# Attention block of a decoder layer: cross attention's probabilities divided before they are turned, its outputs kept by channel, and a new order of its jobs

## The chip, the cores and the metric

The kernel runs on one core of a Trainium2 chip. The metric is the device time of one execution in microseconds (us), lower is better.

## The reference, cut to what matters

A layer with three parts over x of 16 batches x 512 tokens x 256 channels: a gated long convolution with an MLP, attention, and a low-rank feed-forward part, each followed by a residual sum and a layer norm. The change is in the second. With 16 heads of 16 channels:

```python
q, k, v = heads(x @ Wq + bq), heads(x @ Wk + bk), heads(x @ Wv + bv)
y = softmax(where(causal, q k^T / 4, -inf)) @ v              # 512 x 512 a head
qc = heads(x @ Wcq + bcq)
kc, vc = heads(ctx @ Wck + bck), heads(ctx @ Wcv + bcv)      # 64 context rows a batch
y = y + softmax(qc kc^T / 4) @ vc                            # 512 x 64 a head
out = y @ Wp + bp;  x = layernorm(x + out)
```

## The kernel before, in words

P is 128, T 512 tokens, QT 4 blocks of 128 tokens, KT 2 halves of the channels (8 heads each, HE), CL 64 context rows, NG 4 groups of HG 4 heads. The function `attend` runs one software pipeline over the batches. `over_steps` goes through b = -2 .. 15; each step walks a table of 44 slots, `SLOTS`, and every engine walks the same table in order, with semaphores between them. There is no scheduler: the table and the order in which each engine's `step` calls its pieces are the order of the work. A step does at the same time

- the self attention of batch b (`back`): in slot u < 40 PE forms unit u of the turned scores in `ps_w` (L1392), ACT takes exp of it into `pt` (L1516), POOL cuts the diagonal (L1606), and two slots after the last unit of a chunk PE multiplies with the values into `ps_o` (`outputs`, L1408); ACT copies `ps_o` to `so` (L1499), PE turns it (L1416), and DVE's `divide` takes the reciprocal of the sum, multiplies and adds the result to `y` (L1704, L1706, L1710);
- the row maxima of batch b+1: one tile of 128 x 512 scores in a slot into one of two banks `ps_s` (PE, L1380, L1381), reduced by DVE (L1743, called here "the maximum of the slot"). PE's `wait(pe, maxed, NS * b + s - 1)` lets it start tile s only when the maximum of tile s-2 has been taken;
- `jobs` named in the table, which share three banks `ps_j` in turn; each waits for the job three places before it on its bank to be cleared. Class `lead` is for batch b+2 (t, q, k: x turned, queries and keys in three bf16 parts), `front` for b+1 (c, kc, s, w, o, r, v, vc, n), `tail` for b-1 (y, p: the output projection, residual, layer norm).

Cross attention is in the front jobs. s0 to s7 (half k of the heads, block qt of tokens): PE forms the scores of 128 tokens x (8 heads x 64 rows) (L125 to L127 on `km_hi`), DVE takes the maximum of each head (L1666) and subtracts it into `sd` (L1669). w0 to w7 (one pair of heads each): PE turns four blocks of `sd` (L1346), ACT takes exp into `ptc` (L1480). o0 to o3 (four heads each): PE multiplies two pairs with `valc`, whose 64 columns hold two heads, each of 32 columns: 16 channels, a column of ones for the sum, padding (L1352); ACT copies to `sc` (L1483). r0 to r3: PE turns that back to tokens (L1357), DVE takes the reciprocal (L1677) and multiplies into `y` (L1679). In the tail, y0 and y1 turn `y` to channels (L1361), ACT and DVE split it in a high and a low part (L1487, L1683), p0 and p1 project.

DVE's order in a slot is: the slot's jobs, `divide` where one is due, the maximum of the slot. ACT's: exp of the unit, jobs, middle parts of q and k, the copy to `so`, layer norm pieces. POOL's: the cut, low parts, `context_keys`, `ln_root`.

## Time and profile before

| | |
|---|---|
| median of 3 runs | 2197.38 us (2192.62 to 2197.82) |
| the profiled execution | 2197.36 us, its span 2195.6 us |
| granted TensorE clock, mean of the span | 0.965 |
| busy share of the span | PE 90%, PE weight loads 61%, DVE 67%, ACT 56%, POOL 40% |

Attention stands between about 780 and 1975 us of the span; before it are the convolution and the gated MLP, behind it the feed-forward part. The chain that ended last is followed back only into the feed-forward part, so attention has to be read from waits, from windows of one step, and from the timeline. In the timeline a start is exact; a duration of DVE or ACT overlaps the next instruction of the same engine by some 0.1 us, so what an instruction costs its engine is the distance from its start to the next start while the engine is never idle.

### The profile page before, as it was taken

How to read it: one execution, taken by the hardware profiler on the slowest of the kernel's cores; microseconds unless marked ns; L12 is line 12 of the kernel's file. 1: busy time of each engine (PE TensorE's matmuls, PEld its weight loads, DVE VectorE, ACT ScalarE, POOL GpSimd, SP SyncE). 2: the span in 40 equal slices, each digit the busy share in tenths (PEclk: the TensorE clock that was granted, in tenths of full speed). 3: DMA queues.
4: the chain of work that ended last, by engine and by line, in shares of the span. 5: the costliest groups of instructions: out<-in, count | busy, mean ns of one | idle time of the engine just before them, and what ended most of it. 6: DMA issues, size and time to landing. Idle time of an engine off the chain costs nothing. (4 is left out here: it accounts for less than half of the span.)

```text
span 2195.6 us, 39396 instructions
## 1 busy us (share of the span) xinstructions
PE 1985.4 (90%) x12897; PEld 1348.4 (61%) x12960; DVE 1468.2 (67%) x2652; ACT 1222.3 (56%) x2425; POOL 883.2 (40%) x1336
## 2 busy tenths in 40 slices
PE   6786949999999868999999999999999999968997
PEld 4665337888888755566566665566655665535554
DVE  6898634555555427777778777777777787724776
ACT  6775535555555423665656656565656556645554
POOL 3443615555555431334333434344333433332222
PEclk9999969999999979999999999999999999978999
DMA  3343121211122244343443344342443334112221
GB/s 116 123 149 125 44 77 68 77 68 69 67 73 76 78 106 91 77 106 72 104 105 85 79 93 103 92 103 64 109 103 80 90 81 94 43 39 66 78 87 66
DMA packets 104787, 188.10 MB, mean 86 GB/s; under 512 B 27961, under 2 KB 78137, under 8 KB 98489
## 3 DMA queue, kind: packets, MB, share of 16 engines
q1 hardware_dynamic: 104632, 186.13, 31.7%
q8 instruction: 86, 1.41, 0.3%
q14 instruction: 69, 0.56, 0.1%
HBM read 110.23 MB, written 58.79 MB: 77 GB/s over the span
## 5 line engine op out<-in xcount | busy, mean ns | idle before, releaser
L1516 ACT ACTIVATE at_pt<-at_ps_w 128x512 f32<-128x512 f32 x640 | 377.8, 598 | 232.8 <-PE at_ps_w L1392 232.7
L1743 DVE TENSOR_REDUCE at_mneg<-at_ps_s 128x1 f32<-128x384 f32 (+3 forms) x704 | 437.3, 636 | 94.9 <-PE at_ps_s L1381 87.3
L1606 POOL TENSOR_SCALAR_AFFINE_SELECT at_pt<-at_pt 128x256 f32<-128x256 f32 (+1 forms) x640 | 233.5, 368 | 576.3 <-ACT at_pt L1516 573.8
L1380 PE MATMUL at_ps_s<-at_ks,at_qs 96*128 96x128 bf16 (+3 forms) x1024 | 259.4, 306 | 25.0 <-DVE at_mneg L1743 22.7
L1392 PE MATMUL at_ps_w<-at_qs,at_ks 97*128 97x512 bf16 (+3 forms) x1024 | 244.3, 301 | 9.0 <-ACT at_pt L1516 5.0
L1380 PEld LDWEIGHTS at_ps_s<-at_ks,at_qs 96*128 96x128 bf16 x1024 | 86.2, 99 | 215.1 <-DVE at_mneg L1743 140.5
L895 POOL TENSOR_TENSOR ml_m_lo<-ml_m,ml_m_hi 128x512 fp32r<-128x512 f32 x80 | 115.9, 1450 | 181.0 <-ACT ml_m_hi L801 180.7
L1408 PE MATMUL at_ps_o<-at_pt,at_val 128*32 128x512 f32 (+3 forms) x2048 | 169.1, 449 | 9.7 <-POOL at_pt L1606 9.5
L1381 PE MATMUL at_ps_s<-at_mask,at_ident 128*128 128x128 bf16 (+1 forms) x641 | 149.4, 233 | 0.0
L834 ACT ACTIVATE ml_gl<-ml_ps_g 128x512 f32<-128x512 f32 x96 | 56.7, 591 | 153.8 <-PE ml_ps_u L127 150.0
L1392 PEld LDWEIGHTS at_ps_w<-at_qs,at_ks 97*128 97x128 bf16 x1024 | 88.3, 98 | 62.9 <-ACT at_pt L1516 14.8
L1559 POOL TENSOR_TENSOR at_parts<-at_rest,at_parts 128x512 bf16<-128x512 f32 x64 | 74.4, 1163 | 130.4 <-ACT at_parts L1493 130.4
L125 PE MATMUL ml_ps_o<-gw_wd,ml_m_hi 128*128 128x256 f32 x320 | 91.8, 287 | 12.8 <-POOL ml_rest L900 7.0
L1022 DVE TENSOR_TENSOR ml_m<-ml_gl,ml_ps_u 128x512 f32<-128x512 f32 x80 | 54.7, 683 | 72.7 <-POOL ml_rest L900 42.0
L381 ACT ACTIVATE pj_zc<-pj_ps_z,pj_tb,pj_tap 128x512 f32<-128x512 f32 x96 | 74.5, 780 | 47.0 <-PE pj_ps_z L127 46.9
L1666 DVE TENSOR_REDUCE at_mcneg<-at_ps_j 128x8 f32<-128x512 f32 x128 | 87.7, 685 | 17.3 <-PE at_ps_j L127 17.2
L1911 ACT ACTIVATE ff_hid<-ff_ps_h,fw_bias 128x512 f32<-128x512 f32 x128 | 79.3, 687 | 35.5 <-PE ff_ps_h L1843 34.2
L1669 DVE TENSOR_TENSOR at_sd<-at_ps_j,at_mcneg 128x512 f32<-128x512 f32 x128 | 88.6, 692 | 13.5 <-DVE at_mcneg L1666 0.5
L1002 DVE TENSOR_TENSOR ml_r<-ml_ps_o,ml_xy 128x1024 f32<-128x1024 f32 x16 | 19.6, 1225 | 116.3 <-PE ml_ps_o L943 116.3
L125 PE MATMUL at_ps_j<-at_x_hi,ea_w_hi 128*128 128x512 f32 x192 | 90.8, 473 | 6.7 <-DVE at_rest L1647 5.2
L125 PE MATMUL pj_ps_z<-pj_x_hi,pj_w_hi 128*128 128x512 f32 x192 | 80.2, 418 | 15.2 <-DVE pj_x_lo L483 15.2
L1408 PEld LDWEIGHTS at_ps_o<-at_pt,at_val 128*32 128x32 f32 x2048 | 51.9, 111 | 66.3 <-issue 44.3
(255 smaller groups left out, 5582.3 us busy)
## 6 DMA issues: line engine op xcount, KB each, us to landing
parts_d<-at_parts SPq DMA_DIRECT2D x64, 384.0 KB, 2.5
at_ks<-parts_d SPq DMA_DIRECT2D x192, 128.0 KB, 7.8
at_qs<-parts_d SPq DMA_DIRECT2D x32, 384.0 KB, 5.7
pj_xin<-in_x SPq DMA_DIRECT2D x16, 512.0 KB, 5.3
gate_d<-pj_zc SPq DMA_DIRECT2D x16, 512.0 KB, 2.7
xv_all<-pj_turned_xv SPq DMA_DIRECT2D x16, 512.0 KB, 4.2
ml_turned_y<-xv_all SPq DMA_DIRECT2D x16, 512.0 KB, 3.4
ml_x<-gate_d SPq DMA_DIRECT2D x16, 512.0 KB, 4.3
```

The lines of the kernel that those rows point to most:

```text
L125: pe.matmul(out, lh, rh, start=first and k == 0, stop=False)
L895: pool.tensor_tensor(m_lo[slot(k, par)][:], m[k % 2][:], m_hi[slot(k, par)][:].bitcast(F32), ALU.subtract).then_inc(m_low, 1)
L1380: pe.matmul(out[:, i, :], qs[par][0:ROWS, h, toks], ks[par][0:ROWS, h, 0:(qt + 1) * P], start=i == 0, stop=False)
L1381: pe.matmul(out[:, :, toks], ident16[:], mask16[:, 0:count, :], start=False, stop=True).then_inc(scored, 1)
L1392: mm = pe.matmul(bank[:, at0:at0 + T - kt * P], ks[par][:, h, kt * P:(kt + 1) * P], qs[par][:, h, kt * P:T], start=True, stop=True)
L1408: mm = pe.matmul(ps_o[j * VW:(j + 1) * VW, kt * P:T], val[par][:, kt, g * HG + j, :], pt[unit % RING][:, at0:at0 + T - kt * P], start=kt = ...
L1516: act.activation(pt[u % RING][:], ps_w[u % 2][:], ACT.Exp, scale=SCALE).then_inc(exped, 1)
L1606: pool.affine_select(out=diag, in_=diag, compare_op=ALU.is_ge, fill=0.0, base=0, pattern=pattern, channel_multiplier=-1).then_inc(cut, 1)
L1666: dve.tensor_reduce(top, scored_c, AX_X, ALU.max, negate=True).then_inc(mc_set, 1)
L1669: dve.tensor_tensor(sd[qt][:].rearrange("p (e s) -> p e s", s=CL), scored_c, top.unsqueeze(2).to_broadcast([P, HE, CL]), ALU.add).then_inc ...
L1743: dve.tensor_reduce(mneg[:, g, h0 % HG:h0 % HG + count, qt], view_score(ps_s[s % 2], qt, count), AX_X, ALU.max, negate=True).then_inc(maxe ...
L1911: act.activation(hid[k % RING][:], ps_h[k % RING][:], ACT.Gelu_apprx_tanh, bias=bias1[:, k:k + 1]).then_inc(gelu_done, 1)
```

## The change

- The probabilities of cross attention are finished by tokens, ahead of the turn: ACT takes exp of `sd` in place one slot behind the job s (`cross_exp`), DVE sums each head's 64 columns and takes the reciprocal two slots behind it (`cross_share`), POOL multiplies (`cross_scale`, two slots behind in its own order). PE waits for four of these before w0 and w4. ACT only copies what PE turned.
- `valc` has no column of ones: two heads are 32 columns, so o0 and o1 take four pairs each (two jobs in place of four), with four products on four strips of the array, and leave the output by channel. ACT copies it to `yc`. The jobs r are gone.
- `divide` writes self attention's part to `y` and adds nothing. In the tail DVE adds the turned `y` to `yc`, ACT makes the high part of the sum, POOL the low part (`output_low`).
- The table of slots is new: w0 to w3 move from slots 18, 21, 22, 23 to 21 to 24; vc from 20 to 18; s4 from 24 to 25; s6 and s7 from 29 and 31 to 28 and 29; o0, o1 stand in 26 and 38.
- Outside attention: 4 memsets and selects fewer at the start of `attend`, and the semaphores of the convolution are cleared at the end of SP's queue in `mlp`.

```diff
@@ -1062,8 +1065,8 @@
 LAG = 2
...
-SLOTS = """c0 c1 kc v0,n3 v1 t0 t1 y0 y1 q0 s0 k0 s1 p0 s2 p1 s3,n0 q1 w0 k1 vc w1 w2 w3,o0 n1,s4 r0 o1 s5 r1
-           s6 - s7 - - w4 w5 w6,o2 w7 r2,o3 n2 r3 - - -""".split()
...
+SLOTS = """c0 c1 kc v0,n3 v1 t0 t1 y0 y1 q0 s0 k0 s1 p0 s2 p1 s3,n0 q1 vc k1 - w0 w1 w2 n1,w3 s4 o0 s5
+           s6 s7 - - - - w4 w5 w6 w7 o1 n2 - - - -""".split()
...
-        valc = n.sb("valc", [P, HE, 2, VW])
+        valc = n.sb("valc", [P, HE, 2, HD])
...
-        sc = n.sb("sc", [P, T])
-        rden, rdenc = n.sb("rden", [P, QT, HG]), n.sb("rdenc", [P, QT, HG])
-        y = [n.sb(f"y{i}", [P, QT, H, HD]) for i in range(2)]
-        ys = n.sb("ys", [P, QT, HG, HD])
+        shares = [n.sb(f"shares{i}", [P, HE]) for i in range(2)]
+        rden = n.sb("rden", [P, QT, HG])
+        y = n.sb("y", [P, QT, H, HD])
+        yc = [n.sb(f"yc{i}", [P, KT, T]) for i in range(2)]
...
+
+            names = SLOTS[u - later] if u >= later else []
+            return [j for j in names if j[0] == "s" and shown(j, b)]
 
         def before(job, b):
...
@@ -1341,27 +1351,23 @@
                     mm = pe.transpose(bank[0:H, 0:P], mneg[:, i].rearrange("p h q -> p (h q)"), ident[:])
                 elif kind == "w":
                     k, own = i // QT, slice(i % QT * P, (i % QT + 1) * P)
-                    cleared([f"s{QT * k + q}" for q in range(QT)], name, b)
+                    pe.wait_ge(cross_scaled, KT * QT * b + QT * (k + 1))
                     for q in range(QT):
                         mm = pe.transpose(bank[:, q * P:(q + 1) * P], sd[q][:, own], ident[:])
                 elif kind == "o":
-                    cleared([f"w{2 * i}", f"w{2 * i + 1}"], name, b)
+                    cleared([f"w{QT * i + a}" for a in range(QT)], name, b)
                     if i == 0:
                         pe.wait_ge(*clear("vc", b))
-                    for a in range(2):
-                        mm = pe.matmul(bank[a * 2 * VW:(a + 1) * 2 * VW, :], valc[:, 2 * i + a].rearrange("p a v -> p (a v)"),
-                                       ptc[:, (2 * i + a) % (HE // 2), :], start=True, stop=True)
-                elif kind == "r":
-                    cleared([f"o{i}"], name, b)
-                    for q in range(QT):
-                        mm = pe.transpose(bank[:, q * P:(q + 1) * P], sc[:, q * P:(q + 1) * P], ident[:])
+                    for a in range(QT):
+                        mm = pe.matmul(bank[a * 2 * HD:(a + 1) * 2 * HD, :], valc[:, QT * i + a].rearrange("p a v -> p (a v)"),
+                                       ptc[:, a, :], start=True, stop=True)
                 elif kind == "y":
-                    pe.wait_ge(y_added, NG * (b + 1))
+                    pe.wait_ge(y_set, NG * (b + 1))
                     for q in range(QT):
                         mm = pe.transpose(bank[:, q * P:(q + 1) * P],
-                                          y[npar][:, q].rearrange("p h d -> p (h d)")[:, i * P:(i + 1) * P], ident[:])
+                                          y[:, q].rearrange("p h d -> p (h d)")[:, i * P:(i + 1) * P], ident[:])
                 elif kind == "p":
-                    cleared(["y0", "y1"], name, b)
+                    pe.wait_ge(y_low, 2 * (b + 1))
                     for q in (2 * i, 2 * i + 1):
                         mm = products3(pe, bank[:, (q % 2) * D:(q % 2 + 1) * D], pairs(yt_hi, yt_lo, slice(q * P, (q + 1) * P)),
                                        pairs(w_hi[4], w_lo[4], slice(0, D)))
...
                 if kind == "t":
                     if i == 0:
@@ -1475,16 +1481,22 @@
                     wait(act, max_placed[i], 16 * b)
                     act.activation(mrow[:, i, :], bank[0:H, 0:P], ACT.Copy).then_inc(clear(name, b)[0], 1)
                 elif kind == "w":
-                    if i % 2 == 0:
-                        wait(act, front_ready, at(f"o{i // 2 - 2}", b) if i >= HE // 2 else at(f"o{i // 2 + 2}", b - 1))
-                    act.activation(ptc[:, i % (HE // 2), :], bank[:], ACT.Exp, scale=SCALE).then_inc(clear(name, b)[0], 1)
+                    if i % QT == 0:
+                        wait(act, front_ready, at("o0", b) if i else at("o1", b - 1))
+                    act.activation(ptc[:, i % QT, :], bank[:], ACT.Copy).then_inc(clear(name, b)[0], 1)
                 elif kind == "o":
-                    wait(act, front_ready, at(f"r{i - 1}", b) if i >= 1 else at("r3", b - 1))
-                    act.activation(sc[:], bank[:], ACT.Copy).then_inc(clear(name, b)[0], 1)
+                    wait(act, y_low, 2 * (b - 2) + i + 1)
+                    act.activation(yc[npar][:, i, :], bank[:], ACT.Copy).then_inc(clear(name, b)[0], 1)
                 elif kind == "y":
+                    act.wait_ge(*clear(name, b))
                     if i == 0:
                         wait(act, tail_ready, at("p1", b - 1))
-                    act.activation(yt_hi[:, i, :], bank[:], ACT.Copy).then_inc(y_high, 1)
+                    act.activation(yt_hi[:, i, :], yc[npar][:, i, :], ACT.Copy).then_inc(y_high, 1)
+
+            def cross_exp(name, b):
+                act.wait_ge(*clear(name, b))
+                qt = int(name[1]) % QT
+                act.activation(sd[qt][:], sd[qt][:], ACT.Exp, scale=SCALE).then_inc(cross_exped, 1)
 
             def middle(name, b):
 
@@ -1515,10 +1527,12 @@
                         wait(act, summed, NCH * b + CHUNK_OF[early] + 1 if early >= 0 else NCH * (b - 1) + CHUNK_OF[early + NU] + 1)
                         act.activation(pt[u % RING][:], ps_w[u % 2][:], ACT.Exp, scale=SCALE).then_inc(exped, 1)
                     for name in jobs:
-                        job(name, of_batch(name, b))
+                        job(name, of_batch(name, b), 1 - par)
                     for name in jobs:
                         if name[0] in "qk" and name != "kc":
                             middle(name, b + 2)
+                    for name in crossed(b, u, 1):
+                        cross_exp(name, b + 1)
                     if is_last(b) and u in FEED_SLOTS:
                         feed_high(FEED_SLOTS.index(u))
                     if back(b) and u - LAG in LAST_UNIT[1::2]:
...
@@ -1583,6 +1593,19 @@
                 pool.tensor_tensor(lnr[:], lnv[:], mhalf[:], ALU.pow).then_inc(lnr_set, 1)
                 pool.wait_ge(lnr_set, 2 * b + 1)
                 pool.tensor_tensor(shift, shift, lnr[:], ALU.mult).then_inc(lnr_set, 1)
+
+            def cross_scale(name, b):
+                number = KT * QT * b + int(name[1])
+                pool.wait_ge(cross_shared, number + 1)
+                qt = int(name[1]) % QT
+                scores = sd[qt][:].rearrange("p (e s) -> p e s", s=CL)
+                pool.tensor_tensor(scores, scores, shares[int(name[1]) % 2][:].unsqueeze(2).to_broadcast([P, HE, CL]),
+                                   ALU.mult).then_inc(cross_scaled, 1)
+
+            def output_low(name, b, npar):
+                i = int(name[1])
+                pool.wait_ge(y_high, 2 * b + i + 1)
+                pool.tensor_tensor(yt_lo[:, i, :], yc[npar][:, i, :], yt_hi[:, i, :].bitcast(F32), ALU.subtract).then_inc(y_low, 1)
 
             def residual(b):
                 pool.wait_ge(res_loaded, 16 * (b + 1))
...
                         if name[0] in "qk" and name != "kc":
                             low_part(name, b + 2)
+                        if name[0] == "y":
+                            output_low(name, b - 1, 1 - par)
+                    for name in crossed(b, u, 2):
+                        cross_scale(name, b + 1)
...
@@ -1663,24 +1692,16 @@
                     scored_c = bank[:].rearrange("p (e s) -> p e s", s=CL)
                     top = mcneg[:, qt, k * HE:(k + 1) * HE]
                     dve.wait_ge(front_ready, at(name, b))
+                    wait(dve, cross_shared, KT * QT * (b - 1) + i + 1)
                     dve.tensor_reduce(top, scored_c, AX_X, ALU.max, negate=True).then_inc(mc_set, 1)
                     wait(dve, front_ready, at("w3", b) if k else at("w7", b - 1))
                     dve.wait_ge(mc_set, KT * QT * b + i + 1)
                     dve.tensor_tensor(sd[qt][:].rearrange("p (e s) -> p e s", s=CL), scored_c,
                                       top.unsqueeze(2).to_broadcast([P, HE, CL]), ALU.add).then_inc(done, 1)
-                elif kind == "r":
-                    dve.wait_ge(front_ready, at(name, b))
-                    src = bank[:].rearrange("p (q h v) -> p q h v", h=HG, v=VW)
-                    if i == 0:
-                        wait(dve, tail_ready, at("y1", b - 2))
-                    wait(dve, *(clear(f"r{i - 1}", b) if i else clear("r3", b - 1)))
-                    dve.reciprocal(rdenc[:], src[:, :, :, HD]).then_inc(rdenc_set, 1)
-                    dve.wait_ge(rdenc_set, NG * b + i + 1)
-                    dve.tensor_tensor(y[npar][:, :, i * HG:(i + 1) * HG, :], src[:, :, :, 0:HD],
-                                      rdenc[:].unsqueeze(3).to_broadcast([P, QT, HG, HD]), ALU.mult).then_inc(done, 1)
                 elif kind == "y":
-                    dve.wait_ge(y_high, 2 * b + i + 1)
-                    dve.tensor_tensor(yt_lo[:, i, :], bank[:], yt_hi[:, i, :].bitcast(F32), ALU.subtract).then_inc(done, 1)
+                    dve.wait_ge(tail_ready, at(name, b))
+                    dve.wait_ge(*clear("o%d" % i, b))
+                    dve.tensor_tensor(yc[npar][:, i, :], bank[:], yc[npar][:, i, :], ALU.add).then_inc(done, 1)
                 elif kind == "p":
                     dve.wait_ge(tail_ready, at(name, b))
                     dve.wait_ge(xb_set, b + 1)
...
@@ -1697,17 +1718,26 @@
                             settle(dve, dve_settled)
                             dve.bn_aggr(mv[:, q, :], bn[:, q, :]).then_inc(aggr, 1)
 
-            def divide(b, par, g):
+            def cross_share(name, b):
+                i = int(name[1])
+                number = KT * QT * b + i
+                dve.wait_ge(cross_exped, number + 1)
+                sums = mcneg[:, i % QT, i // QT * HE:(i // QT + 1) * HE]
+                dve.tensor_reduce(sums, sd[i % QT][:].rearrange("p (e s) -> p e s", s=CL), AX_X, ALU.add).then_inc(cross_summed, 1)
+                dve.wait_ge(cross_summed, number + 1)
+                wait(dve, cross_scaled, number - 1)
+                dve.reciprocal(shares[i % 2][:], sums).then_inc(cross_shared, 1)
+
+            def divide(b, g):
                 dve.wait_ge(out_turned, NG * b + g + 1)
                 src = ps_o[:].rearrange("p (q h v) -> p q h v", h=HG, v=VW)
-                wait(dve, y_added, NG * b + g)
+                wait(dve, y_set, NG * b + g)
+                if g == 0:
+                    wait(dve, tail_ready, at("y1", b - 1))
                 dve.reciprocal(rden[:], src[:, :, :, HD]).then_inc(rden_set, 1)
                 dve.wait_ge(rden_set, NG * b + g + 1)
-                dve.tensor_tensor(ys[:], src[:, :, :, 0:HD], rden[:].unsqueeze(3).to_broadcast([P, QT, HG, HD]),
-                                  ALU.mult).then_inc(y_set, 1)
-                dve.wait_ge(y_set, NG * b + g + 1)
-                own = y[par][:, :, g * HG:(g + 1) * HG, :]
-                dve.tensor_tensor(own, own, ys[:], ALU.add).then_inc(y_added, 1)
+                dve.tensor_tensor(y[:, :, g * HG:(g + 1) * HG, :], src[:, :, :, 0:HD],
+                                  rden[:].unsqueeze(3).to_broadcast([P, QT, HG, HD]), ALU.mult).then_inc(y_set, 1)
 
             def feed_low(k):
                 dve.wait_ge(fw.w_high, k + 1)
@@ -1730,8 +1760,10 @@
                         if name[0] == "n" or name[0] in "wo" or name == "kc":
                             continue
                         job(name, of_batch(name, b), 1 - par)
+                    for name in crossed(b, u, 2):
+                        cross_share(name, b + 1)
                     if back(b) and u - 2 * LAG in LAST_UNIT[1::2]:
-                        divide(b, par, LAST_UNIT[1::2].index(u - 2 * LAG))
+                        divide(b, LAST_UNIT[1::2].index(u - 2 * LAG))
                     if is_last(b) and u - 2 in FEED_SLOTS:
                         feed_low(FEED_SLOTS.index(u - 2))
```

DVE's queue in a full step, before: from the maximum of slot 25 to that of slot 33. `at_mcneg<-at_ps_j` with `at_sd` is a job s, `at_mneg` the maximum of a slot, `at_rdenc` with `at_y` a job r.

```order
L1666 TENSOR_REDUCE at_mcneg<-at_ps_j 128x8
L1669 TENSOR_TENSOR at_sd<-at_ps_j,at_mcneg 128x512
L1743 TENSOR_REDUCE at_mneg<-at_ps_s 128x1
L1677 RECIPROCAL at_rdenc<-at_ps_j 128x16
L1679 TENSOR_TENSOR at_y<-at_ps_j,at_rdenc 128x4x64
L1743 TENSOR_REDUCE at_mneg<-at_ps_s 128x1
L1666 TENSOR_REDUCE at_mcneg<-at_ps_j 128x8
L1669 TENSOR_TENSOR at_sd<-at_ps_j,at_mcneg 128x512
L1743 TENSOR_REDUCE at_mneg<-at_ps_s 128x1 x2
L1666 TENSOR_REDUCE at_mcneg<-at_ps_j 128x8
L1669 TENSOR_TENSOR at_sd<-at_ps_j,at_mcneg 128x512
L1743 TENSOR_REDUCE at_mneg<-at_ps_s 128x1 x2
```

These are s5, r1, s6 and s7 with the maxima of slots 27 to 32. The same place in the changed kernel, behind s5:

```order
L1726 TENSOR_REDUCE at_mcneg<-at_sd 128x8
L1729 RECIPROCAL at_shares<-at_mcneg 128x8
L1775 TENSOR_REDUCE at_mneg<-at_ps_s 128x1
L1696 TENSOR_REDUCE at_mcneg<-at_ps_j 128x8
L1699 TENSOR_TENSOR at_sd<-at_ps_j,at_mcneg 128x512
L1775 TENSOR_REDUCE at_mneg<-at_ps_s 128x1
L1696 TENSOR_REDUCE at_mcneg<-at_ps_j 128x8
L1699 TENSOR_TENSOR at_sd<-at_ps_j,at_mcneg 128x512
L1726 TENSOR_REDUCE at_mcneg<-at_sd 128x8
L1729 RECIPROCAL at_shares<-at_mcneg 128x8
L1775 TENSOR_REDUCE at_mneg<-at_ps_s 128x1
```

Here the pair `at_mcneg<-at_sd` and `at_shares` is one `cross_share`: those of s4 and s5 stand here, with s6 and s7 between them, and those of s6 and s7 follow ahead of the maxima of slots 30 and 31. Four of them have come in among the maxima of slots 27 to 31, and the job r of that place is gone.

## Rows read from the trace of the kernel before

**Rows 1.** The page: busy time of each engine over the span.
```profile
PE 1985.4 (90%) x12897; PEld 1348.4 (61%) x12960; DVE 1468.2 (67%) x2652; ACT 1222.3 (56%) x2425; POOL 883.2 (40%) x1336
```

**Rows 2.** One line of ACT, once a step: first and last start.
```profile
L1464 ACT ACTIVATE at_kc_hi<-at_kc x16: 311/311/312, 806.7 to 1853.9; 128x128 fp32r<-128x128 f32 x16
```

**Rows 3.** Windows of one full step: us, busy PE, PEld, DVE, ACT, POOL, clock, DMA.
```profile
1291.35:1361.53 70.18, 67.82 (x512) 43.31 (x515) 54.30 (x107) 42.11 (x82) 27.30 (x54) 1.00 0.39 90
```

**Rows 4.** Who waited for whom in that step: total us, times, longest.
```profile
PEld at_ps_s L1380 <- DVE at_mneg L1743: 8.1, 15, 0.8
...
PE at_ps_s L1380 <- DVE at_mneg L1743: 0.7, 2, 0.4
PE at_ps_j L125 <- ACT at_ptc L1480: 0.7, 1, 0.7
```

**Rows 5.** Timeline of PE: start, us, what; slots 25 and 26.
```profile
1331.18 0.61 PE L1357 MATMUL at_ps_j<-ea_ident,at_sc 128*128 128x128 f32 x4
1331.72 1.07 PE L1408 MATMUL at_ps_o<-at_pt,at_val 128*32 128x512 f32 x8
1332.72 0.34 PE L1380 MATMUL at_ps_s<-at_ks,at_qs 96*128 96x384 bf16 x1
...
1333.26 1.08 PE L1352 MATMUL at_ps_j<-at_ptc,at_valc 128*64 128x512 f32 x4
1334.27 0.34 PE L1380 MATMUL at_ps_s<-at_ks,at_qs 96*128 96x384 bf16 x1
```

**Rows 6.** Timeline of DVE, slots 12 and 13.
```profile
1308.15 0.69 DVE L1666 TENSOR_REDUCE at_mcneg<-at_ps_j 128x8 f32<-128x512 f32 x1 [0.23 <-PE at_ps_j L127]
1308.95 0.69 DVE L1669 TENSOR_TENSOR at_sd<-at_ps_j,at_mcneg 128x512 f32<-128x512 f32 x1
1309.56 0.68 DVE L1743 TENSOR_REDUCE at_mneg<-at_ps_s 128x2 f32<-128x512 f32 x1
1310.16 0.68 DVE L1688 TENSOR_TENSOR at_r<-at_ps_j,at_r 128x512 f32<-128x512 f32 x1
...
1311.04 0.42 DVE L1706 TENSOR_TENSOR at_ys<-at_ps_o,at_rden 128x256 f32<-128x256 f32 x1
1311.49 0.42 DVE L1710 TENSOR_TENSOR at_y<-at_y,at_ys 128x256 f32<-128x256 f32 x1
1311.84 0.69 DVE L1743 TENSOR_REDUCE at_mneg<-at_ps_s 128x2 f32<-128x512 f32 x1
```

**Rows 7.** Timeline of DVE: the maxima of slots 17, 18; a vc; s5 and a job r.
```profile
1319.68 1.14 DVE L1743 TENSOR_REDUCE at_mneg<-at_ps_s 128x1 f32<-128x384 f32 x2
...
1323.77 0.60 DVE L1641 TENSOR_TENSOR at_valc<-at_ps_j,ea_brow 64x128 f32<-64x128 f32 x2
...
1335.67 0.69 DVE L1666 TENSOR_REDUCE at_mcneg<-at_ps_j 128x8 f32<-128x512 f32 x1 [0.41 <-PE at_ps_j L127]
...
1337.54 0.25 DVE L1677 RECIPROCAL at_rdenc<-at_ps_j 128x16 f32<-128x16 f32 x1
...
1338.17 0.55 DVE L1743 TENSOR_REDUCE at_mneg<-at_ps_s 128x1 f32<-128x384 f32 x1
```

**Rows 8.** Timeline of PE: scores of slot 20, start of 27, scores of 33, start of 34.
```profile
1322.10 0.38 PE L1380 MATMUL at_ps_s<-at_ks,at_qs 96*128 96x512 bf16 x1
...
1334.51 0.38 PE L1392 MATMUL at_ps_w<-at_qs,at_ks 97*128 97x384 bf16 x2
...
1343.35 0.40 PE L1380 MATMUL at_ps_s<-at_ks,at_qs 96*128 96x128 bf16 x4 [0.26 <-DVE at_mneg L1743]
1343.81 0.38 PE L1392 MATMUL at_ps_w<-at_qs,at_ks 97*128 97x384 bf16 x2
```

**Rows 9.** Windows in the step b = -1, which has no self attention; columns as in rows 3.
```profile
840.00:860.00 20.00, 14.08 (x83) 7.42 (x86) 17.54 (x34) 3.88 (x7) 1.16 (x1) 0.99 0.58 107
```

**Rows 10.** Groups of POOL by line: forms, count, busy, mean ns.
```profile
L1573 POOL TENSOR_TENSOR at_km_lo<-at_kc_lo,ea_heads 128x512 fp32r<-128x512 f32 x32 | 33.4, 1046 | 0.0
L895 POOL TENSOR_TENSOR ml_m_lo<-ml_m,ml_m_hi 128x512 fp32r<-128x512 f32 x80 | 115.9, 1450 | 181.0 <-ACT ml_m_hi L801 180.7
```

41 lines of the change are left out of this document (23 added, 18 removed).

## The prediction

> **What bounds the kernel now.** The page comes first [rows 1]: PE is busy 90% of the span and DVE 67%. The shares are means over three different parts, so one full step of attention is read next. A line that runs once a step starts at 806.7 and last at 1853.9, 15 steps on [rows 2]: 69.8 us a step, some 1047 us in all. In one step of 70.18 us PE is busy 67.8 at full clock, DVE 54.3, ACT 42.1, POOL 27.3 [rows 3]. The other engines have air on average, and PE hardly waits: 0.7 us for a maximum, 0.7 for a copy of ACT, little else [rows 4]. So in the mean PE sets the pace. But its weight loads are held for maxima of DVE for 8.1 us in 15 pieces [rows 4]: the two run shoulder to shoulder for stretches. Where DVE has more to do than PE, PE waits, whatever the mean: in the step without self attention a window shows DVE 17.54 of 20 us busy and PE 14.08 [rows 9]. PE can be only two tiles ahead of DVE's maxima, and nothing that DVE can do later or has left over earlier helps a crowded stretch. That is the point from which I read this change.
>
> **PE's part.** Removed are four jobs r: one costs PE 0.54 us, from its start to the next piece's [rows 5]; without a product behind it some 0.1 less, so about 2.0 a step. Four jobs o of 1.01 us each [rows 5] become two with four products on four strips. The nearest row is the self attention's first product, of the same shape (four of 32 columns over 512): from 1331.72 to 1332.72, 1.00 us [rows 5]. So o costs 2.0 in place of 4.0 a step. The other bound is that the strips overlap no better than today's two (2.0 us a job, nothing saved); I take the row of the same shape. PE loses 4.0 us a step. If PE's sum were all that counts, that would be the gain.
>
> **DVE's part.** Prices are distances of starts in a busy stretch [rows 6]. A reduction with a dependent follower takes 0.80 (1308.15 to 1308.95), a job s 1.41, a maximum of 512 columns 0.60 (1309.56 to 1310.16), of 384 0.13 less by its duration [rows 7]. The add that divide loses is 0.35 (1311.49 to 1311.84), a job r 0.63 (1337.54 to 1338.17) [rows 7]. One cross_share is a reduction of 128x512 with a dependent reciprocal: 0.80, and for the reciprocal 0.17 (0.25 in duration, less the 0.08 by which others' durations overlap: 0.68 against 0.60). Together **0.97 us**; bounds: 0.85 were there no gap between the two, 1.05 with the reciprocal at its whole duration. Eight are 7.8 us a step; r gives back 2.5, the adds 1.4. The sum is +3.9, and DVE would be busy 58 of a step, which by itself decides nothing. The new reduction reads SBUF, not PSUM. The two rows that differ in just this cost the same: the add from SBUF and the multiplication from PSUM both take 0.42 [rows 6]. The Trainium skill, VectorE: DVE Perf Modes, section on the TRN2 errata, gives VectorE a fixed 58 cycles for SBUF and 120 for PSUM, which would make each share 0.065 us cheaper and the whole 8 us faster than I say; the rows show no such difference, so I don't take it.
>
> **The crowded stretches.** *Slots 10 to 20.* Here DVE hardly idles already. Its maxima of slots 17 and 18 end at 1320.82 [rows 7]. The change puts in ahead of that point four shares (3.88) and vc, which comes from slot 20 (0.6), and takes out one add (0.35): +4.1, so they end near 1325.0. PE's scores of slot 20 need the maximum of slot 18. They began at 1322.10 [rows 8]; now they can't before 1325.0. **+2.9 us.**
>
> *Slots 27 to 33.* DVE starts s5 at 1335.67 [rows 7]. Three jobs s (4.23), one r (0.63), two short and three long maxima (0.94 and 1.80) are 7.6 and end at 1343.27. PE's scores of slot 33, which need the maximum of slot 31, start at 1343.35 after a wait for just that [rows 8]. So the stretch from PE's slot 27 (1334.51) to 34 (1343.81), 9.30 us [rows 8], is already set by DVE. The change puts four shares in and one r out ahead of the same maximum: 3.88 - 0.63 = **+3.25 us**. That PE has a job r less here is worth nothing.
>
> *Slots 21 to 26.* PE sets the pace: r0 (-0.54) and one o of two (-1.1 with the gap before it) go, w0 comes in (+0.45, a job w by the same distance as a turn without product): **-1.2**. The wait of 0.7 for ACT's copies stays, as the four w and the four layer norm pieces still meet there.
>
> *Slots 34 to 9.* PE sets the pace: r2 and r3 (-1.0) and one o (-1.1) go. o1 now follows w7 with only one tile's scores and one unit between, and ACT's copy of w7 is due some 0.5 later: **-1.6**.
>
> A step: 2.9 + 3.25 - 1.2 - 1.6 = +3.3 us. Steps b = 0 to 14 have it all: 15 x 3.3 = **+50**. In step -1 DVE is the limit throughout [rows 9] and gets 7.8 more and 2.5 less: +5.3 at most, nothing at least; I take **+4**. At the end the low part of the projection's input goes over DVE, ACT and POOL instead of ACT and DVE: POOL's 1.05 to 1.45 [rows 10] and a hand-over more, less one add: **+1.5**. Sum: +55 on the profiled execution's 2197.4, which is the median of the runs too: **2252 us**.
>
> **Costed at nothing.** ACT gets eight exp and loses two copies, some 4 of the 28 us that it has free in a step [rows 3]; its exp of a job s stands one slot ahead of the share that waits for it, and is done when DVE comes there. POOL gets eight multiplications of the form of L1573, 1.05 each, and two low parts: +11 of 43 free us [rows 3, 10]. The multiplication of s3 must be done before PE's w0. DVE hands its sum over near 1324.3, POOL is done near 1325.5, and PE, held by the maximum of slot 18, comes to w0 at 1325.5: even. Were PE not held, this would be its next wait, 1 to 1.5 us. The cuts behind a multiplication on POOL are needed two slots later. The memsets at the start and the cleared semaphores of SP wait for nothing that PE needs.
>
> **The rivals.** *PE stays the bound (faster).* DVE's air of 16 us a step [rows 3] would have to take up the shares. Then each step is 4.0 shorter, 16 x 4.0 less 1.5 at the end: 2197 - 62 = 2135 us. It decides from the point where a share costs 3.3/8 = 0.41 less than my 0.97, that is below 0.56; a single reduction with no reciprocal already costs 0.60. The Trainium skill, Perfetto Trace Analysis, section Identifying Performance Opportunities, says that improving the most-contended engine is what improves a kernel; by it this case is the likeliest. Against it speaks the wait at slot 33. Chance 0.10.
>
> *Only one of the two stretches is exposed.* PE may have more slack in slots 10 to 20 than I see, since it hardly waits there today, or DVE may catch up within slots 19 and 20. Without the +2.9: 0.4 x 15 + 5.5 = 2209; without the +3.25, about 2204; if the one that falls away also uncovers PE's saving there, 2180 to 2195. Chance 0.17, of which 0.08 below 2191.
>
> *The chain over four engines is slower than its pieces, or the strips don't overlap.* If POOL takes 1.45 a piece, w0 and w4 wait 0.4 longer: 15 x 0.8 = +12, 2264. If a job o costs 2.0, it falls where PE sets the pace: 15 x 2 = +30, 2282. Both: 2294. Chance 0.13.
>
> **How the numbers follow.** The forecast, 2252 with a range of its own from 2225 to 2275 (a share at 0.85 is 15 less, at 1.05 10 more, step -1 gives 4 less or 1 more, and a few us for what I read by eye), has 0.60. The range from 2175 to 2280 leaves out the first rival (0.10) and the top of the third (0.06). A measurement of this kernel tells 0.3%, some 6.6 us, from no change. Faster by more: 0.10 + 0.08 = 0.18. Within: 0.05, the middle of the second rival. Slower: 0.77.
>
> **What would show it.** In a step of the changed kernel: a period near 73.5 us; PE waiting for `at_mneg` by 5 us or more, at slots 17 to 20 and 29 to 33; DVE without a gap there; a job o of four products at 1.0 us; `at_shares` 0.8 after the start of its reduction; w0 and w4 waiting for POOL by less than 1 us. I am wrong if the period is under 70, if PE's longest waits are for POOL or ACT, or if DVE shows gaps inside slots 27 to 31.

## The result, and the profile after

| | before | change |
|---|---|---|
| median | 2196.03 us (2192.62 to 2197.82, 4 runs) | 2275.17 us (2271.19 to 2276.71, 4 runs) |
| ratio to before, 95% interval | | 1.0359 (1.0345 to 1.0372) |
| profiled span, mean granted clock | 2195.6 us, 0.965 | 2275.0 us, 0.952 |

The change makes the kernel 79 us slower. PE has less to do over the whole span, 1966.1 us against 1985.4 [rows 1], and DVE has 33 us more, 1501.2 against 1468.2. The page of the changed kernel, busy time of each engine:

```profile
PE 1966.1 (86%) x12704; PEld 1320.2 (58%) x12704; DVE 1501.2 (66%) x2716; ACT 1272.4 (56%) x2521; POOL 1044.7 (46%) x1494
```

DVE's share of the span even fell, from 67 to 66%, because the span grew more than its work. Read by shares alone, no engine looks fuller than before but POOL. So the time has to be looked for stretch by stretch. The line that runs once a step, and a window of one full step (columns: stretch, us, busy PE, PEld, DVE, ACT, POOL, clock, DMA share, GB/s).

```profile
L1470 ACT ACTIVATE at_kc_hi<-at_kc x16: 310/311/312, 808.9 to 1922.7; 128x128 fp32r<-128x128 f32 x16
```

```profile
1547.30:1622.39 75.09, 66.50 (x500) 41.46 (x500) 56.25 (x111) 45.15 (x87) 37.41 (x65) 0.98 0.38 87
```

A step takes 75.1 us in place of 70.18 [rows 3]. PE works in 66.5 of them and stands 8.6, where it stood 2.4. Who is waited for in this step (total us, times, longest):

```profile
PEld at_ps_s L1386 <- DVE at_mneg L1775: 11.5, 14, 1.5
...
PE at_ps_s L1386 <- DVE at_mneg L1775: 5.1, 8, 1.2
...
PE at_ps_j L1356 <- POOL at_sd L1602: 1.4, 1, 1.4
```

In rows 4 PE stood 0.7 us for DVE's maxima. Now it is 5.1, and there is a wait for POOL that was not there. Both have a place. First slots 27 to 33, the timeline of DVE from s5 on (start, us, what). From 1594.46 to beyond 1604 DVE has no gap over the 0.03 us between a sum and the reciprocal that needs it.

```profile
1594.46 0.69 DVE L1696 TENSOR_REDUCE at_mcneg<-at_ps_j 128x8 f32<-128x512 f32 x1 [0.41 <-PE at_ps_j L127]
1595.26 0.69 DVE L1699 TENSOR_TENSOR at_sd<-at_ps_j,at_mcneg 128x512 f32<-128x512 f32 x1
1595.87 0.68 DVE L1726 TENSOR_REDUCE at_mcneg<-at_sd 128x8 f32<-128x512 f32 x1
1596.58 0.20 DVE L1729 RECIPROCAL at_shares<-at_mcneg 128x8 f32<-128x8 f32 x1
1596.70 0.51 DVE L1775 TENSOR_REDUCE at_mneg<-at_ps_s 128x1 f32<-128x384 f32 x1
...
1603.14 0.68 DVE L1726 TENSOR_REDUCE at_mcneg<-at_sd 128x8 f32<-128x512 f32 x1
1603.85 0.20 DVE L1729 RECIPROCAL at_shares<-at_mcneg 128x8 f32<-128x8 f32 x1
1603.97 0.64 DVE L1775 TENSOR_REDUCE at_mneg<-at_ps_s 128x1 f32<-128x512 f32 x1
```

And PE in the same stretch, which waits for one maximum after another:

```profile
1597.26 0.39 PE L1386 MATMUL at_ps_s<-at_ks,at_qs 96*128 96x512 bf16 x1 [0.50 <-DVE at_mneg L1775]
1599.12 0.39 PE L1386 MATMUL at_ps_s<-at_ks,at_qs 96*128 96x512 bf16 x1 [1.19 <-DVE at_mneg L1775]
...
1603.29 0.39 PE L1386 MATMUL at_ps_s<-at_ks,at_qs 96*128 96x512 bf16 x1 [0.72 <-DVE at_mneg L1775]
```

The second place is w0, at the end of the crowded slots 10 to 20. The timeline of PE:

```profile
1579.98 0.39 PE L1386 MATMUL at_ps_s<-at_ks,at_qs 96*128 96x512 bf16 x1 [0.73 <-DVE at_mneg L1775]
...
1582.04 1.09 PE L1356 MATMUL at_ps_j<-ea_ident,at_sd 128*128 128x128 f32 x4 [1.39 <-POOL at_sd L1602]
1583.06 2.56 PE L1414 MATMUL at_ps_o<-at_pt,at_val 128*32 128x384 f32 x24
```

POOL's own timeline says why the multiplication of s3 is late. DVE had handed its sum over at about 1579.2. POOL works its queue in order, and ahead of this multiplication there stood still the rest of a cut, the low part of q1 and another cut; the inverse square root of the layer norm (`ln_root`, whose L1593 takes 1.02) had just run in front of them. The multiplication starts 1.6 us after the hand-over:

```profile
1577.74 1.02 POOL L1593 TENSOR_TENSOR at_lnr<-at_lnv,at_mhalf 128x4 f32<-128x4 f32 x1
...
1578.99 0.41 POOL L1629 TENSOR_SCALAR_AFFINE_SELECT at_pt<-at_pt 128x256 f32<-128x256 f32 x1
1579.37 1.16 POOL L1569 TENSOR_TENSOR at_parts<-at_rest,at_parts 128x512 bf16<-128x512 f32 x1
1580.47 0.41 POOL L1629 TENSOR_SCALAR_AFFINE_SELECT at_pt<-at_pt 128x256 f32<-128x256 f32 x1
1580.85 1.05 POOL L1602 TENSOR_TENSOR at_sd<-at_sd,at_shares 128x512 f32<-128x512 f32 x1
```

After this wait the time lost is more than the wait. Windows of three us around it: the granted clock is 0.81 and then 0.63 of the full one, that is, part of the time at the 1.2 GHz level. In that time four turns take 1.09 us in place of 0.60, and 24 products 2.56 in place of 1.50.

```profile
1577.00:1580.00 3.00, 2.20 (x12) 1.14 (x11) 2.66 (x8) 2.70 (x5) 2.67 (x7) 1.00 0.00 0
1580.00:1583.00 3.00, 1.61 (x7) 0.91 (x7) 1.78 (x3) 2.38 (x5) 3.00 (x5) 0.81 0.38 131
1583.00:1586.00 3.00, 3.00 (x28) 1.31 (x28) 0.00 (x0) 1.07 (x3) 0.87 (x3) 0.63 0.40 132
1586.00:1589.00 3.00, 3.00 (x28) 2.62 (x27) 2.12 (x5) 3.00 (x7) 0.41 (x2) 1.00 0.02 5
```

Each of the steps 1 to 13 of the change has such a stretch at the lower clock; the kernel before has none in steps 0 to 13. Over the whole of attention, from the starts of L1464 before and L1470 after: the first is 2.2 us later (808.9 against 806.7), step -1 is 1.3 longer, step 0 2.5, step 1 6.3, the twelve steps 2 to 13 take 899.2 against 842.7, 4.7 more each. Step 14 is 8.8 longer, step 15 with its tail 2.3, and the feed-forward part is unchanged within a us. That is 2.2 + 1.3 + 2.5 + 6.3 + 56.5 + 8.8 + 2.3 = 79.9, against spans that differ by 79.4.

### The profile page after: what moved, and what is told of

It is laid out like the page before. It is cut to its first block and busy times, and to the rows that moved or that the text cites. A ratio compares the mean times of both kernels' runs of the same rounds, so it can differ in the third digit from the quotient of the medians.

```text
span 2275.0 us, 39293 instructions
## 1 busy us (share of the span) xinstructions
PE 1966.1 (86%) x12704; PEld 1320.2 (58%) x12704; DVE 1501.2 (66%) x2716; ACT 1272.4 (56%) x2521; POOL 1044.7 (46%) x1494
## 5 line engine op out<-in xcount | busy, mean ns | idle before, releaser
L1528 ACT ACTIVATE at_pt<-at_ps_w 128x512 f32<-128x512 f32 x640 | 373.1, 593 | 161.6 <-PE at_ps_w L1398 159.6
L1629 POOL TENSOR_SCALAR_AFFINE_SELECT at_pt<-at_pt 128x256 f32<-128x256 f32 (+1 forms) x640 | 228.5, 364 | 367.4 <-ACT at_pt L1528 364.8
L1602 POOL TENSOR_TENSOR at_sd<-at_sd,at_shares 128x512 f32<-128x512 f32 x128 | 133.6, 1044 | 193.8 <-DVE at_shares L1729 190.9
L1414 PE MATMUL at_ps_o<-at_pt,at_val 128*32 128x512 f32 (+3 forms) x2048 | 183.0, 482 | 16.5 <-POOL at_pt L1629 16.3
L1387 PE MATMUL at_ps_s<-at_mask,at_ident 128*128 128x128 bf16 (+2 forms) x704 | 174.8, 248 | 0.0
L1499 ACT ACTIVATE at_sd<-at_sd 128x512 f32<-128x512 f32 x128 | 80.1, 626 | 75.4 <-DVE at_sd L1699 75.4
L1414 PEld LDWEIGHTS at_ps_o<-at_pt,at_val 128*32 128x32 f32 x2048 | 56.8, 120 | 84.2 <-issue 50.1
L1356 PE MATMUL at_ps_j<-ea_ident,at_sd 128*128 128x128 f32 x512 | 84.8, 292 | 18.4 <-POOL at_sd L1602 18.4
```

Of the source, the lines that this page charges most:

```text
L1356: mm = pe.transpose(bank[:, q * P:(q + 1) * P], sd[q][:, own], ident[:])
L1387: pe.matmul(out[:, :, toks], ident16[:], mask16[:, 0:count, :], start=False, stop=True).then_inc(scored, 1)
L1414: mm = pe.matmul(ps_o[j * VW:(j + 1) * VW, kt * P:T], val[par][:, kt, g * HG + j, :], pt[unit % RING][:, at0:at0 + T - kt * P], start=kt = ...
L1528: act.activation(pt[u % RING][:], ps_w[u % 2][:], ACT.Exp, scale=SCALE).then_inc(exped, 1)
L1602: pool.tensor_tensor(scores, scores, shares[int(name[1]) % 2][:].unsqueeze(2).to_broadcast([P, HE, CL]), ALU.mult).then_inc(cross_scaled, 1)
L1629: pool.affine_select(out=diag, in_=diag, compare_op=ALU.is_ge, fill=0.0, base=0, pattern=pattern, channel_multiplier=-1).then_inc(cut, 1)
```

## The experiments

Two theories stood from the start. **Place:** DVE's new sums are dear because they stand in stretches that DVE sets; PE's saving is real but lies elsewhere. **POOL:** what costs is the new hand-over ahead of w0, by POOL's queue and by the clock behind the wait. Beside them a rival to both: what costs is not the arithmetic but the new table of slots. Twelve kernels were run, in the order in which the questions came. Three of them leave out a part of the division: pe_alone all of it, no_sum the sum, no_scale the multiplication.

| run | median us | ratio to before, 95% | a step |
|---|---|---|---|
| the change | 2275.2 | 1.0359 (1.0345 to 1.0372) | 75.1 |
| pe_alone | 2147.8 | 0.9787 (0.9759 to 0.9815) | 67.1 |
| no_sum | 2212.5 | 1.0082 (1.0053 to 1.0111) | 71.3 |
| double_sum | 2366.3 | 1.0783 (1.0752 to 1.0814) | 81.9 |
| no_scale | 2247.9 | 1.0243 (1.0213 to 1.0273) | 72.6 or 74.2 |
| ln_later | 2273.4 | 1.0340 (1.0319 to 1.0361) | 75.1 |
| spread | 2241.7 | 1.0199 (1.0182 to 1.0216) | 71.0 or 73.0 |
| move_p1 | 2216.9 | 1.0089 (1.0069 to 1.0110) | 70.5 |
| evened | 2177.0 | 0.9904 (0.9886 to 0.9922) | 67.4 to 70.0 |
| old_p1 | 2177.6 | 0.9910 (0.9895 to 0.9924) | 68.9 |
| old_evened | 2160.7 | 0.9834 (0.9820 to 0.9848) | 67.8 |
| order_b | 2186.4 | 0.9949 (0.9932 to 0.9966) | 67.9 to 70.9 |
| order_c | 2246.2 | 1.0238 (1.0209 to 1.0266) | 71.4 to 74.8 |

The last four stand beside 9 and 11 runs of the kernel before with medians of 2196.5 and 2197.1, the first four beside 3 with 2195.1, those between beside 7 with 2196.9. A step is the distance of two starts of the line that runs once a step (L1470 in the change), in steps 2 to 13; where one number stands, it is that of the window shown, and most of these steps are within half a us of it.

Step -1 differs as well, and not in the same way: it takes 67.8 us before, 69.2 in the change, 62.6 in pe_alone, 72.2 in evened, 75.5 in move_p1, 75.7 in order_c, 76.4 in order_b and 82.2 in spread. A time of the whole kernel is therefore not 15 times the step.

### PE's part alone

```diff
-                    pe.wait_ge(cross_scaled, KT * QT * b + QT * (k + 1))
+                    cleared([f"s{QT * k + q}" for q in range(QT)], name, b)
...
-                    act.activation(ptc[:, i % QT, :], bank[:], ACT.Copy).then_inc(clear(name, b)[0], 1)
+                    act.activation(ptc[:, i % QT, :], bank[:], ACT.Exp, scale=SCALE).then_inc(clear(name, b)[0], 1)
...
-                    for name in crossed(b, u, 1):
-                        cross_exp(name, b + 1)
...
-                    for name in crossed(b, u, 2):
-                        cross_scale(name, b + 1)
...
-                    wait(dve, cross_shared, KT * QT * (b - 1) + i + 1)
...
-                    for name in crossed(b, u, 2):
-                        cross_share(name, b + 1)
```

> The changed kernel without its work by tokens: no exp of sd in place, no cross_share, no cross_scale; ACT takes exp of what PE turned, as before. The probabilities of cross attention are not divided by their sum. Theory (DVE's crowded stretches cost the time, PE's own saving is real): the step is PE's again, 70.2 - 4.0 = about 66.2 us, so 2196 - 62 = 2134 us, and PE waits for maxima by under 1.5 us a step. Rival (PE's saving is not what it looks: the four strips or the new order give it back): 2170 us or more.

Measured: 2147.76 us. It is 14 us above what was expected, and far under the rival's 2170. The window of one step of pe_alone, and PE's waits for the maxima in it:

```profile
1468.27:1535.37 67.10, 64.67 (x500) 40.74 (x500) 50.46 (x95) 40.71 (x80) 29.47 (x57) 1.00 0.41 96
```

```profile
PE at_ps_s L1386 <- DVE at_mneg L1768: 1.1, 1, 1.1
```

PE works 64.67 us in place of 67.82 [rows 3] and the step is 3.1 shorter. PE's saving is real, 3.15 a step, somewhat less than the 4.0 of the prediction, and all of it reaches the step when DVE is not loaded. So the table of slots is not what costs by itself: this run has the change's table, and its steps 0 to 13 are at full clock. What costs is the division by tokens in this table: ACT's exp in place, DVE's sums, POOL's multiplications and their hand-overs, 2275 - 2148 = 127 us together. The old arithmetic in the change's table was not run.

### The sum left out, and the sum twice

```diff
-                dve.tensor_reduce(sums, sd[i % QT][:].rearrange("p (e s) -> p e s", s=CL), AX_X, ALU.add).then_inc(cross_summed, 1)
-                dve.wait_ge(cross_summed, number + 1)
```

> The changed kernel without the reduction of cross_share; the reciprocal is taken of what stands in mcneg, so the division is by a wrong number. DVE loses 0.72 us eight times a step, all other engines keep their work and their chain. Theory (DVE's crowd): PE's waits for maxima go from 5.1 to about 1 us a step, the third share of the first half comes earlier and so does POOL, the step goes from 75.1 to 69 or 70, 2275 - 15 x 5.5 = 2190 us. Rival (the chain ACT, DVE, POOL, PE and POOL's queue cost the time): the step keeps 73 or more, 2245 us.

```diff
...
                 dve.wait_ge(cross_exped, number + 1)
+                wait(dve, cross_spare, number)
...
+                dve.tensor_reduce(spare[:], sd[i % QT][:].rearrange("p (e s) -> p e s", s=CL), AX_X, ALU.add).then_inc(cross_spare, 1)
```

> The changed kernel with the reduction of cross_share done twice (once into a spare tile). DVE gets 0.72 us eight times a step. Theory (the crowded stretches are DVE's, each microsecond there is one of the step): 75.1 + 5.8 = 81 us a step, 2275 + 16 x 5.8 = 2368 us. Rival (DVE's 19 us of air in a step take up a part): under 2320 us.

Measured: 2212.46 and 2366.31 us. One step of no_sum, with PE's two main waits, then of double_sum:

```profile
1366.50:1437.80 71.30, 65.99 (x502) 41.80 (x500) 51.06 (x102) 45.43 (x88) 37.24 (x64) 0.98 0.39 91
```

```profile
PE at_ps_j L1356 <- POOL at_sd L1602: 2.8, 2, 2.1
PE at_ps_s L1386 <- DVE at_mneg L1773: 1.1, 1, 1.1
```

```profile
1529.61:1611.53 81.92, 69.85 (x500) 42.79 (x500) 61.07 (x119) 45.20 (x88) 37.30 (x65) 0.94 0.33 79
```

```profile
PE at_ps_s L1387 <- DVE at_mneg L1778: 9.2, 9, 1.3
```

Eight sums more are 4.8 us of DVE's work (56.25 to 61.07) and make this step 6.8 longer, a step of 2 to 13 in the mean 6.0 (80.9 against 74.9). Eight fewer take 5.2 off DVE and 3.8 off the step. DVE is idle 19 of 75 us in a step of the change and its busy share is 75%, and yet each us put on it at these places comes out as more than one us of time. The excess in double_sum has a place: the clock is 0.94 and PE is busy 69.85 with the same 500 groups that take 66.50 in the change. Taking sums away gives less back than that, since POOL's wait then stands free: 2.8 us, and the step stays at 71.3 where 69 to 70 was expected. no_sum ended 22 us above its expectation of 2190. The place theory is borne out, and with it a second limit behind it.

### POOL's multiplication left out

```diff
-                    pe.wait_ge(cross_scaled, KT * QT * b + QT * (k + 1))
+                    pe.wait_ge(cross_shared, KT * QT * b + QT * (k + 1))
...
-                    for name in crossed(b, u, 2):
-                        cross_scale(name, b + 1)
...
-                wait(dve, cross_scaled, number - 1)
```

> The changed kernel without POOL's multiplication (cross_scale); PE's w0 and w4 wait for DVE's reciprocal instead. Cross attention is not divided by its sums. Theory (w0 waits 1.4 us for POOL, whose queue holds ln_root and a low part between the third and the fourth multiplication, and after that wait PE runs some 3.5 us at a granted clock of half): the wait and the slow piece go, clock 1.00 throughout the step, 75.1 - 2.9 = 72.2 us, 2275 - 43 = 2232 us, while PE's waits for maxima stay at 5 us. Rival (PE was late anyway, the wait turns into one for a maximum): 2265 us or more.

Measured: 2247.88 us. One step, and PE's waits for the maxima:

```profile
1604.49:1677.09 72.60, 65.33 (x500) 40.75 (x500) 56.25 (x111) 44.94 (x88) 29.69 (x57) 1.00 0.38 91
```

```profile
PE at_ps_s L1386 <- DVE at_mneg L1772: 5.1, 8, 1.2
```

The waits for maxima are those of the change to a tenth, 5.1 in 8 pieces; the wait for POOL is gone, and in this step the clock is 1.00. The step is 2.5 shorter: 1.4 of wait and 1.2 of PE's busy time (66.50 to 65.33).

Not every step is like that. Four of the steps 2 to 13 take 74.2 and again have a stretch at the lower clock, in another place: it begins at 1365.4, behind the stands for maxima of slots 29 to 33, and four turns there take 1.06. The next step has the same stands, and its clock stays at 1.00. So DVE's waits too can be followed by the lower clock. The steps 2 to 13 are 1.7 us shorter in the mean than in the change, and the kernel 27 us, not the 43 that were expected. Two costs, then: PE's 5.1 us a step of waiting for DVE, and about 2 for POOL's hand-over with the clock behind it, 2.5 where the clock stays full.

### The layer norm's root two slots later

Can POOL's part be had by order alone?

```diff
-                    if u == P1_SLOT + 1 and shown("p1", b):
+                    if u == P1_SLOT + 3 and shown("p1", b):
                         ln_root(b - 1)
```

> The changed kernel with one thing moved: POOL's ln_root stands two slots later, behind the multiplication of s3 and not ahead of it. Theory (POOL's queue between the third and the fourth multiplication makes w0 wait 1.4 us, and the slow clock follows from that wait): 1.85 us of ln_root leave the way, w0 waits under 0.3, clock 1.00, 72.5 us a step, 2236 us. Rival (ACT's layer norm pieces, which stand in slots 19 to 22, now wait for ln_root and hold the exp of the units behind them, so the wait only changes its name): 74 us a step or more, 2258 us.

Measured: 2273.37 us, so nothing. The timeline of PE in a step of ln_later: w0 is no longer held, but what stands behind it is.

```profile
1578.60 0.62 PE L1356 MATMUL at_ps_j<-ea_ident,at_sd 128*128 128x128 f32 x4
...
1580.79 2.79 PE L1414 MATMUL at_ps_o<-at_pt,at_val 128*32 128x384 f32 x24 [1.57 <-POOL at_pt L1629]
```

The root now sits in front of POOL's cut for the next outputs, and the wait of 1.39 for the multiplication has become one of 1.57 for the cut, again with the lower clock after it (2.79 for the 24 products). The wait changed its name and nothing else. The rival named for this run held in its number, by another way than it said: ACT did wait 1.06 us for the root, but what held PE was the cut in POOL's own queue.

### The jobs s spread, and one job moved

```diff
-SLOTS = """c0 c1 kc v0,n3 v1 t0 t1 y0 y1 q0 s0 k0 s1 p0 s2 p1 s3,n0 q1 vc k1 - w0 w1 w2 n1,w3 s4 o0 s5
-           s6 s7 - - - - w4 w5 w6 w7 o1 n2 - - - -""".split()
+SLOTS = """c0 c1 kc v0,n3 v1 t0 t1 y0 y1 q0 s0 k0 s1 p0 s2 p1 n0 q1 s3 k1 vc - - w0 w1,n1 w2 w3 s4
+           o0 s5 - s6 - s7 - - - w4 w5,n2 w6 w7 o1 - -""".split()
```

> The changed kernel with its jobs thinned out: s3 in 18, w0 to w3 in 23 to 26, s4 to s7 in 27, 29, 31, 33, w4 to w7 in 37 to 40, o1 in 41. Theory: the second stretch has its shares two slots apart and DVE's excess over PE falls from 3 to some 1.5 us; w0 comes late enough for POOL, so its wait and the slow clock go; the first stretch keeps its crowd. 72 us a step, 2228 us. Rival (DVE's sum over the step counts, not its place): 75 us, 2272 us.

```diff
-SLOTS = """c0 c1 kc v0,n3 v1 t0 t1 y0 y1 q0 s0 k0 s1 p0 s2 p1 s3,n0 q1 vc k1 - w0 w1 w2 n1,w3 s4 o0 s5
+SLOTS = """c0 c1 kc v0,n3 v1 t0 t1 y0 y1 q0 s0 k0 s1 p0 s2 - s3,n0 q1 vc k1 p1 w0 w1 w2 n1,w3 s4 o0 s5
```

> The changed kernel with p1 alone moved, from slot 15 to slot 20. With it go 2.4 us of DVE (residual add, layer norm statistics) and 1.4 of PE out of the first crowded stretch, and ln_root on POOL behind the multiplication of s3. Theory: the stretch from slot 10 to 21 is 1 us shorter, w0's wait for POOL and the slow clock go (-2.9): 71.3 us a step, 2218 us, with the second stretch as it was (11.8 us from slot 27 to 34). Rival as for spread: no change, 2272 us.

Measured: 2241.66 and 2216.92 us. One step of spread with PE's waits, then of move_p1:

```profile
1530.38:1601.37 70.99, 64.98 (x496) 42.08 (x500) 56.38 (x111) 45.01 (x87) 37.48 (x65) 0.98 0.41 93
```

```profile
PE at_ps_o L1414 <- issue: 2.1, 1, 2.1
PE at_ps_s L1386 <- DVE at_mneg L1775: 1.9, 3, 1.0
```

```profile
1584.10:1654.64 70.54, 64.39 (x496) 40.81 (x500) 56.16 (x111) 44.98 (x88) 37.47 (x65) 1.00 0.40 93
```

DVE has the same 56.2 us in both as in the change. Spread brings the waits for maxima from 5.1 to 1.9; other waits came up in their place, one of 2.1 us that the trace does not explain among them. Its steps 2 to 13 take 71.7 in the mean, as the 72 that were expected. That it ended 14 us above its 2228 lies in step -1, 13.0 us longer than in the change: there PE waits 8.9 us for the load of x (`ea_xin<-x_d`), against 4.4, and has a mean clock of 0.75, against 0.83. move_p1 touches a single job: p1, whose additions and statistics DVE has to do, leaves slot 15, among the crowded ones, for the empty slot 20. A step falls from 75.1 to 70.5 and the time by 58 us, three quarters of what the change had cost. Slots 10 to 20 take 20.75 in place of 22.65 and slots 21 to 26 take 10.36 in place of 13.02, while slots 27 to 33 stay at 11.83, as was expected. The wait for POOL is gone too, since p1 pulls `ln_root` with it; so this run moves both of the change's costs in slots 10 to 26 and does not divide them. The time came out at its 2218 with a step 0.8 shorter than expected and a step -1 6.3 longer than in the change.

### The same work evened out, and the control on the old arithmetic

```diff
...
+SLOTS = """c0 c1 kc v0,n3 v1 t0 t1 y0 y1 s0 s1 q0 s2 k0 - s3 p0,n0 vc q1 p1 w0 k1 w1 w2 w3 s4 - s5 o0 s6 - s7
+           - - n1 - w4 w5,n2 w6 w7 - o1 - -""".split()
```

> The changed kernel with a whole new table, laid out so that DVE's and PE's work by rows' durations grow evenly over the slots: s0, s1 in 9, 10, s2 in 12, s3 in 15, p0 in 16, p1 in 19, vc in 17, w0 in 20, w1 to w3 in 22 to 24, s4 to s7 in 25, 27, 29, 31, w4 to w7 in 36 to 39, o1 in 41. Theory: DVE has 56 us for a step in which PE needs 65 (67.1 less its 2.1 us of waits where the work by tokens was left out), so with even work the waits for maxima fall to some 3 us and the step to about 68: 2196 - 15 x 2.2 = 2163 us, faster than both kernels. Rival (the chain over ACT, DVE, POOL and PE needs more slots than there are): above 70.2 a step, 2196 us or more.

Measured: 2177.03 us, ratio 0.9904 (0.9886 to 0.9922): the changed arithmetic with all its work on DVE and POOL is 1% faster than the kernel before, in another order. That is 14 us above what was expected. The steps 2 to 13 are about as expected, 68.3 in the mean; step -1 is 4.4 us longer than in the kernel before, and what follows the start of step 14 is 2.6 longer.

```profile
1559.98:1628.38 68.40, 64.87 (x496) 41.78 (x500) 56.03 (x111) 44.92 (x87) 37.23 (x65) 0.98 0.39 94
```

That leaves a question which the runs on the change can't answer: is it the arithmetic that wins here, or would the kernel before win as much by an order? Two controls on the kernel before, its arithmetic untouched (the first moves vc from slot 20 to 18 as well, where the change has it):

```diff
-SLOTS = """c0 c1 kc v0,n3 v1 t0 t1 y0 y1 q0 s0 k0 s1 p0 s2 p1 s3,n0 q1 w0 k1 vc w1 w2 w3,o0 n1,s4 r0 o1 s5 r1
+SLOTS = """c0 c1 kc v0,n3 v1 t0 t1 y0 y1 q0 s0 k0 s1 p0 s2 - s3,n0 q1 w0,vc k1 p1 w1 w2 w3,o0 n1,s4 r0 o1 s5 r1
```

> The kernel before, its arithmetic untouched, with the one move that won the changed kernel 58 us: job p1 from slot 15 to slot 20 (and vc from 20 to 18, where the changed kernel has it). My theory says that the move paid because four shares of 0.84 us had crowded DVE's slots 10 to 20; without them PE sets the pace there, so a step stays at 69.8 to 70.2 and the time at 2185 to 2200. Rival: p1's old place was bad by itself, and the shares have no part in it; then the step falls by about 4 here as well, to 66, and the time to about 2135.

```diff
...
+SLOTS = """c0 c1 kc v0,n3 v1 t0 t1 y0 y1 s0 s1 q0 s2 k0 - s3 p0,n0 vc q1 p1 w0 k1 w1 w2 w3,o0 s4 r0 s5 o1 s6 r1
+           s7 - - n1 w4 w5 w6,n2,o2 w7 r2,o3 - r3 - -""".split()
```

> The kernel before, its arithmetic untouched, in the evened order of jobs (the order of the run evened as near as four jobs o and four jobs r let it be). My theory: PE is busy 67.8 us of a step of 70.2, so an order can win it 2.4 a step at most and hardly more than half of that: 2175 to 2197, that is no better than the changed arithmetic in its own evened order (2177). If it comes under 2170, the change of arithmetic is worth nothing even in the best order I know; if it comes at 2190 or over, the changed arithmetic needs the new order and then wins by 13 us or more. Rival: the evened order suits only what it was made for and ends over 2200 here, with PE waiting for ACT's or PE's own chain of o and r.

Measured: 2177.61 and 2160.70 us. Neither was expected so low. One step of each:

```profile
1358.76:1427.68 68.92, 67.39 (x512) 43.23 (x515) 54.23 (x107) 42.55 (x81) 27.16 (x55) 1.00 0.40 96
```

```profile
1552.43:1620.27 67.84, 66.94 (x512) 43.50 (x516) 54.31 (x107) 41.97 (x82) 27.24 (x55) 1.00 0.39 95
```

The move of p1, with vc, wins 19 us on the old arithmetic too, against 58 on the new. So about a third of its gain needs no shares, and I was wrong that PE alone set the pace before. A step is 1.3 us shorter: 0.5 of it in slots 10 to 20, where w0 no longer waits 0.3 for s3, and 0.7 in slots 21 to 26, where the wait of 0.7 for a copy of ACT [rows 4] is gone. The other 39 us hang on the new arithmetic, on DVE's crowding and POOL's wait with the clock behind it together. And the evened order takes the old arithmetic to 2160.7, 16 us below the new arithmetic in its own (0.9834 and 0.9904, the intervals apart). PE works 2 us more a step in old_evened than in evened and stands 0.9 in place of 3.5. **The fastest kernel of the study that computes the whole layer is the one before, with another table of slots.** It is at full clock in all the steps 0 to 13; in evened nine of them have a stretch at the lower clock.

### Two more orders for the changed arithmetic

```diff
...
+SLOTS = """c0 c1 kc v0,n3 v1 t0 t1 y0 s0 q0 s1 - y1 s2 k0 s3 p0 vc q1 p1 k1 w0 w1 w2,n0 w3 s4 - s5 o0 s6 - s7 - - n1 - w4 w5 w6 - w7 o1,n2 - -""".split()
```

> The changed arithmetic in a third order: jobs s one or two slots apart throughout, w0 to w3 two slots further from s3 than in the run evened (s3 15, w0 21), p1 in slot 19, w4 in 35 four slots behind s7. It asks whether the changed arithmetic can come under the 2160.7 of the old one in its evened order. PE's own work is 64.9 us a step against 66.9, so 2 us a step is there to win; but each hand-over (DVE's sum, POOL's multiplication) and each maximum behind a share takes some back: PE stood 3.5 us in the run evened, against 0.9 in the old arithmetic. My theory: the stands hardly shrink, 2165 to 2180. Rival: the stands came from w0 alone standing too close behind s3; then a step falls to 66 to 67 and the time under 2160.

```diff
...
+SLOTS = """c0 c1 kc v0,n3 v1 y0 t0 t1 y1 s0 q0 s1 - s2 k0 s3 q1 p0 vc k1 p1 w0 w1 w2 w3 s4 - s5 - s6 s7 o0 n1 n0 - - - w4 w5 w6 w7 o1,n2 - -""".split()
```

> The changed arithmetic in a fourth order: s3 in slot 15, w0 in 21, p1 in 20, s6 and s7 side by side in 28 and 29 with the layer norm's turns behind them, w4 in 35. Four shares of DVE (those of s4 to s7) fall in slots 26 to 31, as in the change, but vc, p1 and s5 stand farther away. My theory: the pair of s6 and s7 with its two shares makes a crowded stretch again, and PE waits there by 1 to 2 us more than in the run order_b: 2175 to 2200. Rival: only the load over ten slots counts, and it ends within 5 us of order_b.

Measured: 2186.41 and 2246.15 us. In the tables as run, w4 stands in slot 36 and 37, and s6 and s7 of order_c in 29 and 30, one or two slots later than the expectations say. Two steps of order_b at different clocks, and PE's wait for maxima, which the trace gives in the same numbers in both:

```profile
1085.54:1156.39 70.85, 66.78 (x500) 42.52 (x500) 56.03 (x111) 44.99 (x87) 37.45 (x65) 0.95 0.39 91
...
1567.04:1634.96 67.92, 63.74 (x500) 41.14 (x500) 55.98 (x111) 44.56 (x88) 37.17 (x65) 1.00 0.40 96
```

```profile
PE at_ps_s L1385 <- DVE at_mneg L1774: 2.4, 3, 1.7
```

At full clock this order is as short as evened, but six of its steps are 1 to 3 us longer, the first one shown with the same waits at a clock of 0.95, and step -1 takes 76.4 us (72.2 in evened). So it came out 6 us above its expected range. In order_c, PE's waits in one step:

```profile
PE at_ps_s L1385 <- DMA at_ks<-parts_d: 2.4, 1, 2.4
...
PE at_ps_s L1385 <- DVE at_mneg L1774: 1.8, 4, 0.7
PE at_ps_o L1413 <- POOL at_pt L1628: 1.5, 1, 1.5
```

The maxima are 1.8 us, fewer than in order_b, so the crowding that I expected of s6 and s7 side by side did not come. The cost is elsewhere: PE waits 2.4 us for the keys of the next batch to be loaded, 17.1 us in nine pieces over the whole kernel, where order_b and the change have no such wait. Both theories given for this run missed it.

The trace says why the load is late. The turn n0 stands 17 slots later in this table than in the change, in slot 33. SyncE (SP) issues the loads in one queue, in order, and its copy of n0's row (L1245) stands ahead of the load of the keys (L1240). SP waits 18.0 us in one piece for that row and issues the copy at 1575.33, and the keys only behind it. From SP's waits and timeline, and PE's:

```profile
SPq L1245 <- ACT at_mrow L1481: 24.1, 2, 18.0
```

```profile
1575.33 0.52 SPq L1245 DMA_DIRECT2D at_qs<-at_mrow  x1
...
1582.60 2.92 SPq L1240 DMA_DIRECT2D at_ks<-parts_d  x6
```

```profile
1592.98 0.40 PE L1385 MATMUL at_ps_s<-at_ks,at_qs 96*128 96x128 bf16 x4 [2.36 <-DMA at_ks<-parts_d]
```

In the step of the change shown above the same load is issued from 1594.49 on, 28 us before the window ends; here it is 14 us before. The table with n0 put back was not run.

## Why the prediction was right, and where it was not

The time came out at 2275, inside the range of 2175 to 2280 and slower, 23 us above the 2252 that were predicted. The mechanism is the one it rests on, with one cost left out. Its steps in turn:

- **PE's part, -4.0 a step.** A job o of four products takes 1.00 us (L1362 starts at 1592.06, the next piece at 1593.06), as the row of the same shape said. The saving measures 3.15 in pe_alone at full clock, and 67.10 for the step. Right in kind, 0.85 too large; as a job o came out as priced, the excess lies elsewhere, and no run divides it.
- **DVE's part, a share at 0.97 us.** It measures 0.84: 1569.55 to 1570.38, of which the reciprocal is 0.12 (1570.26 to 1570.38), not 0.17. The lower bound was 0.85. A dependent reciprocal follows its reduction by 0.71, not by 0.80. By this the crowded stretches should be about 1 us a step cheaper than predicted. That the source in SBUF makes no difference held: the reduction from `sd` and the one from the bank both take 0.68.
- **Slots 10 to 20, +2.9.** From PE's slot 10 (1557.62) to 21 (1580.27) it is 22.65 against 20.16, +2.5. With a share at 0.84 the sum would have been +2.4.
- **Slots 27 to 33, +3.25.** 1593.29 to 1605.12 is 11.83 against 9.30, +2.5. With 0.84 it would have been +2.7. The trace has the waits there and DVE without a gap, as it was said that it would.
- **Slots 34 to 9, -1.6.** 27.6 against 28.6, -1.0.
- **Slots 21 to 26, -1.2.** This is the step that failed: 13.02 against 12.13, **+0.9**, so 2.1 off. The term "The multiplication of s3 ... even", costed at nothing, was 1.39 us of waiting: DVE handed its sum over before PE came, but POOL's queue ahead of the multiplication (`ln_root`, two cuts, a low part) was counted by its sum and not walked through in order. The text gave "1 to 1.5 us" as the price were PE not held; PE was held and it came all the same. Behind it lies a second cost of which the prediction says nothing, PE at the lower clock for the 24 products and the turns, 1.5 us by the rows above. no_scale puts the two together at 2.5 in a step at full clock and 1.7 in the mean. In move_p1, where both are gone, these slots take 10.36, that is -1.8.
- **Steps.** +3.3 was predicted, +4.7 measured over steps 2 to 13, for misses of 2.1 + 0.6 one way and 0.4 + 0.7 the other.
- **Step -1, +4, and the end, +1.5.** Step -1 measures +1.3, with 2.2 more ahead of it. In the last chain, from the reciprocal `at_rden` to the first addition into `at_r`, it is 9.0 (2039.05 to 2048.05) against 7.65: +1.35.
- **Step 14** was taken as a step like the others and is 8.8 longer. It has no jobs t, q and k, so PE has less to hide DVE behind; PE waits for maxima 5.8 us there (2.1 before) and 3.2 for POOL's cuts (0.5 before), and the clock in its first half is 0.86, where it was 1.00. Step 14 is most of what the steps 2 to 13 leave of the gap. The first half of step 14 in the changed kernel:

```profile
1922.74:1960.00 37.26, 32.34 (x234) 19.84 (x234) 27.78 (x58) 19.56 (x37) 19.41 (x36) 0.86 0.05 7
```

- **The rivals.** That PE stays the bound would have been 2135: the nearest thing to it is pe_alone, 2148, where DVE is spared. The Trainium skill's rule that the most-contended engine is the one to improve (Perfetto Trace Analysis, Identifying Performance Opportunities) fits the runs on the change only stretch by stretch. Over the whole span it doesn't: here PE was the fullest engine of the kernel, lost 3.15 us a step, and the kernel became 3.6% slower. The time worked out for the dearer chain, 2264 to 2294, held the measured one, with POOL's queue and not POOL's speed as its cause: a multiplication took 1.05, as assumed.

- **The signs.** The waits for maxima (5.1), DVE without a gap and the job o at 1.0 came as named. w0 was to wait for POOL by less than 1 us and waited 1.39. The prediction calls itself wrong if PE's longest waits are for POOL. By its sum the longest wait is DVE's, 5.1 against 1.4; as a single piece POOL's is longer, 1.4 against 1.2. So this sign half came true, and it points at the cost that was left out.

The direction was right for the reason given, and double_sum and no_sum show that reason. That the number came this near is in part luck: the share was priced 0.13 too high, which is about 15 us over the kernel, and that covered a part of POOL's wait and the clock, which had no price at all. The forecast's own range, 2225 to 2275, ends where the measurement lies.

What stays open: the 2.1 us of PE in spread that the trace puts down to nothing; why step -1 waits longer for x in spread; why steps 0 and 1 differ from the later ones (+2.5 and +6.3); and whether some table would bring the changed arithmetic below 2160.7.

## What to carry to other kernels

Between engines coupled by a two-deep buffer, work is not moved from a full engine to an idle one but from one stretch to another: ask what the receiving engine has to finish within the slots concerned, not how idle it is over a step. Where a table sets the order, a new piece of work and its place are one decision, and before new arithmetic is credited with a gain, the old arithmetic gets the new order as a control; here the order was worth 36 us to it, and the new arithmetic was 16 us slower than the old one, each in the best order that was tried for it. A hand-over to a queue that seems idle, POOL's or that of the loads, is costed by walking that queue in order up to the instruction. And a wait of TensorE is counted with the slower work that can follow it.

## What the runs showed of the hardware

- A stand of PE can be followed by slower work that costs about as much again. After 0.73 and 1.39 us of waiting close together, the granted clock fell from 1.00 to 0.63 in a window of 3 us, and 24 products took 2.56 us in place of 1.50; after a wait of 1.57 in ln_later, 2.79. In pe_alone a single wait of 1.1 us left a step at 1.00. No run changed the clock alone, so what of the stands brings it down is not shown.
- Whether it falls is not set by the waits alone: two steps of order_b have the same 2.4 us of waits for maxima, and one is at 1.00 with PE busy 63.74, the other at 0.95 with 66.78, 2.9 us longer. In no_scale steps with the same stands for maxima take 72.6 at full clock or 74.2 with a stretch at the lower one.
- Four products of 32 columns over 512 on four strips take 1.00 us for the first values' product and for the new job o alike.
